# An attention and expert layer on eight cores: value groups, first loads, down order and gathers rearranged

**Trace summary.** One profiled execution on the slowest core, in us unless ns is written; L12 is line 12 of the kernel. 1 busy time (PEld: TensorE's weight loads), 2 busy tenths in 40 slices (PEclk: granted clock), 3 DMA queues, 4 the chain that ended last, 5 costly groups with the idle time before them and its releaser, 6 DMA issues.

```text
span 1497.8 us, 23864 instructions; the slowest of 8 cores (1441.3 to 1497.8 us)
## 1 busy us (share of the span) xinstructions
PE 1182.5 (79%) x7067; PEld 695.0 (46%) x7146; DVE 668.2 (45%) x1671; ACT 710.0 (47%) x1117; POOL 322.5 (22%) x307
## 2 busy tenths in 40 slices
PE   4569778897889869888373887898888688788795
PEld 1234424453345423344142664665665465565562
DVE  5443445434461332401346355455464445544645
ACT  0124434565567666688020454544554445445533
POOL 1000030002000020000300234435434334444433
PEclk9789989998999988999675898999999899999997
DMA  9454362325122135000811206106227622751221
GB/s 198 127 123 118 116 146 56 94 55 179 44 85 51 27 120 174 25 15 8 272 44 30 91 29 238 43 25 236 59 87 278 228 80 76 254 197 50 77 79 61
DMA packets 80243, 160.85 MB, mean 107 GB/s; under 512 B 33531, under 2 KB 51164, under 8 KB 75896
## 3 DMA queue, kind: packets, MB, share of 16 engines
q0 software_dynamic: 38816, 85.19, 18.7%
q1 hardware_dynamic: 41158, 74.12, 16.2%
q10 hardware_dynamic: 146, 0.01, 0.0%
HBM read 228.01 MB, written 60.83 MB: 193 GB/s over the span
## 4 chain that ended last, share of the span: by engine, by line
PE 40%; DVE 21%; issue 13%; DMA 9%; ACT 6%; SPq 5%; another core or an unknown queue 4%; DVEq 1%; POOL 1%; ACTq 0%; POOLq 0%
PE pp L757 7%; PE pp L597 6%; PE pp L618 5%; PE pp L775 5%; PE pp L636 4%; DMA xg<-xb_d,ixX 4%; PE pp L657 3%; PE pp L644 3%; DVE yb L1198 3%; SPq L1394 2%; PE pp L671 2%; DVE gub L1226 2%; DVE gub L1225 2%; DVE bst L926 2%
## 5 line engine op out<-in xcount | busy, mean ns | idle before, releaser
L797 ACT ACTIVATE attAB<-pp,consts_s 128x1024 bf16<-128x1024 f32 (+1 forms) x320 | 303.2, 984 | 172.0 <-PE pp L602 99.9
L757 PE MATMUL pp<-xT,wgu_s 128*128 128x256 bf16 x2944 | 349.3, 278 | 18.5 <-issue 11.7
L757 PEld LDWEIGHTS pp<-xT,wgu_s 128*128 128x128 bf16 x2944 | 290.0, 100 | 68.9 <-issue 27.0
L775 PE MATMUL pp<-wd_s,aT 128*128 128x512 bf16 x713 | 193.2, 419 | 57.1 <-DVE aT L1229 47.6
L902 ACT ACTIVATE sgb<-pp,gsb 128x256 bf16<-128x256 f32 x184 | 88.1, 479 | 316.7 <-PE pp L757 216.0
L597 PE MATMUL pp<-qz,kT 128*128 128x512 bf16 (+3 forms) x617 | 184.8, 368 | 42.2 <-ACT attAB L797 38.3
L618 PE MATMUL pp<-attAB,vaug 128*65 128x512 bf16 (+3 forms) x640 | 185.3, 369 | 30.5 <-DVE ytst L1024 29.7
L1261 POOL TENSOR_TENSOR x1f<-x1f,bprep_s 128x1024 f32<-128x1024 f32 x16 | 39.4, 2490 | 597.3 <-DMA x1f<-x_n 597.3
L1225 DVE TENSOR_SCALAR gub<-gub 128x512 bf16<-128x512 bf16 x184 | 54.5, 296 | 249.9 <-ACT gub L906 230.8
L775 PEld LDWEIGHTS pp<-wd_s,aT 128*128 128x128 bf16 x736 | 71.4, 103 | 173.9 <-issue 119.6
L636 PE MATMUL pp<-xsl,wq 128*128 128x512 bf16 x498 | 128.2, 402 | 24.9 <-DVE vaug L979 17.3
(11 more groups left out here) (155 smaller groups left out, 1278.7 us busy)
## 6 DMA issues: line engine op xcount, KB each, us to landing
wq<-wqk SPq DMA_DIRECT2D x64, 256.0 KB, 3.0
wv_s<-wv SPq DMA_DIRECT2D x8, 1024.0 KB, 6.1
swp<-raw SPq DMA_DIRECT2D x256, 32.0 KB, 1.9
x1f<-x_n SPq DMA_DIRECT2D x16, 512.0 KB, 6.4
r_d<-x1f SPq DMA_DIRECT2D x16, 512.0 KB, 3.9
wgu_s<-wgu SPq DMA_DIRECT2D x4, 2048.0 KB, 14.0
xsl<-x_t POOLq DMA_DIRECT2D x4, 1024.0 KB, 13.1
ytsl<-ytst SPq DMA_DIRECT2D x64, 64.0 KB, 2.0
```

What stands on the lines that cost most here:

```text
L757: k = pe.matmul(bank(n % 3)[:, gu * 256:(gu + 1) * 256], w[:, at:at + 128], x[:, c * 256:(c + 1) * 256], start=(c == 0), stop=(c == NCH - 1))
L775: k = pe.matmul(P[2 + h][:, d * 512:(d + 1) * 512], a[:, hc * 256 + h * 128:hc * 256 + (h + 1) * 128], wds[s][:, hc * D + d * 512:hc * D + ...
L797: act.activation(attAB[n % NATT][:].rearrange("p (b t) -> p b t", t=512)[:, :, 0:w], P[n % 2][:].rearrange("p (b t) -> p b t", t=512)[:, : ...
```

**Old kernel.**

| what | before |
|---|---|
| median of 3 runs | 1530.1 us (1505.03 to 1570.51) |
| profiled execution, its own time | 1499.42 us |
| span of its slowest core | 1497.8 us (cores 1441.3 to 1497.8) |
| TensorE busy, matmuls | 1182.5 us (79%) |
| ScalarE busy | 710.0 us (47%) |
| VectorE busy | 668.2 us (45%) |
| GpSimd busy | 322.5 us (22%) |

**Reference program.**

```python
x = L0_attn_x
x = _layernorm(x + _L0_attn_ref(x, ...), axis=-1)
x = _layernorm(x + _L0_ffn_ref(x, ...), axis=-1)
# attention
qkv = jnp.einsum('btc,cd->btd', x, W_attn) + b_attn
q = _apply_rope(q)
k = _apply_rope(k)
att = jnp.einsum('bhqd,bhkd->bhqk', q, k) * scale
att = jax.nn.softmax(jnp.where(causal, att, -jnp.inf), axis=-1)
y = jnp.einsum('bhqk,bhkd->bhqd', att, v)
...
# experts
vals, idx = jax.lax.top_k(h @ router_w.T + router_b, TOP_K)
cw = jnp.sum(one_hot(idx, N_EXPERTS) * softmax(vals)[..., None], axis=1)
for e in range(N_EXPERTS):
    g = h @ gate_up_w[e].T + gate_up_b[e]
    a = _swiglu(g)
    out = out + (a @ down_w[e].T + down_b[e]) * cw[:, e:e + 1]
```

**Modification.**

- The first slice makes its value groups in pairs, one behind each query and key group of pairs 2, 3, 6 and 7, and no longer one behind every pair.
- Of the value tile only the column of ones is filled; the zeroes of the query tiles are written by GpSimd and not by VectorE.
- The output projection's weights are loaded by a note in slice 0 at pair 4 and no longer among the first loads.
- The down product takes chunks 0 to 5 of both row tiles first, then chunks 6 and 7 of both.
- The rows of x are gathered two blocks ahead: block 1's behind block 0's, and block q+2's in the loop behind the gather of the sums.

```diff
-    last = None
+    values = {2: (0, 1), 3: (2, 3), 6: (4, 5), 7: (6, 7)}
     for c in range(8):
-        a, b, v = step(), step(), step()
-        units[a].append(("qk", 0, 8 + c))
-        units[b].append(("qk", 0, c))
-        units[v].append(("v", 0, c % 4, c // 4))
-        if last is not None:
-            notes[b].append(("rope", 0, 8 + last))
-            notes[v].append(("rope", 0, last))
-        last = c
+        for k in range(2):
+            a = step()
+            units[a].append(("qk", 0, 8 * (1 - k) + c))
+            if c in values:
+                n = values[c][k]
+                units[step()].append(("v", 0, n % 4, n // 4))
+            if c > 0:
+                notes[a].append(("rope", 0, 8 * (1 - k) + c - 1))
         if c == 3:
-            notes[v].append(("x", 1))
+            notes[a].append(("x", 1))
...
+            if Q == 0 and c == 4:
+                notes[at[0]].append(("wproj",))
...
             if n == 0:
-                pe.wait_ge(S["qz_ok"], 1)
+                pe.wait_ge(S["qz_ok"], 2)
...
             if c == 0 and j == 0:
+                pe.wait_ge(S["ones_ok"], 1)
                 pe.wait_ge(S["v_ev"], 8 * Q + 8)
...
-            for h in range(2):
-                n = 2 * q + h
-                if n >= 2:
-                    pe.wait_ge(S["dn_ev"], n - 1)
-                for hc in range(NCH):
-                    if h == 0:
-                        pe.wait_ge(S["as_ok"], 8 * q + hc + 1)
-                    for d in range(2):
-                        k = pe.matmul(...)
-                k.then_inc(S["dn_mm"], 1)
+            for part in (range(0, 6), range(6, NCH)):
+                for h in range(2):
+                    n = 2 * q + h
+                    if n >= 2:
+                        pe.wait_ge(S["dn_ev"], n - 1)
+                    for hc in part:
+                        if h == 0:
+                            pe.wait_ge(S["as_ok"], 8 * q + hc + 1)
+                        for d in range(2):
+                            k = pe.matmul(...)
+                    if hc == NCH - 1:
+                        k.then_inc(S["dn_mm"], 1)
...
-        own.put(dve.memset(vaug[:], 1.0))
-        dve.memset(qz[0][64:128, :], 0.0)
-        dve.memset(qz[1][0:64, :], 0.0).then_inc(S["qz_ok"], 1)
+        dve.memset(vaug[:].rearrange("p (n x) -> p n x", x=66)[:, :, 64:65], 1.0).then_inc(S["ones_ok"], 1)
         dve.memset(cwT[:], 0.0).then_inc(S["zeros"], 1)
-        own.sync()
...
         load_x(0)
+        pool.memset(qz[0][64:128, :], 0.0).then_inc(S["qz_ok"], 1)
+        pool.memset(qz[1][0:64, :], 0.0).then_inc(S["qz_ok"], 1)
...
         gather_x(0)
+        gather_x(1)
...
         for q in range(NBLK):
-            if q + 1 < NBLK:
-                gather_x(q + 1)
-                if q >= 1:
-                    gather_wd(q + 1)
+            if q + 1 < NBLK and q >= 1:
+                gather_wd(q + 1)
             if q >= 1:
                 put_sums(q - 1)
                 pool.wait_ge(S["d_rs"], 32 * q)
                 gather_sum(q)
             if q + 2 < NBLK:
+                gather_x(q + 2)
                 gather_gu(q + 2, 0)
...
-        sp.dma_start(out=wproj16[:], in_=wproj_i).then_inc(S["d_wp"], 16)
...
+                elif x[0] == "wproj":
+                    sp.dma_start(out=wproj16[:], in_=wproj_i).then_inc(S["d_wp"], 16)
```

More of the change, by code:

```diff
@@ L490, in build_nc @@
         "d_xg0", "d_xg1", "d_rb0", "d_rb1", "d_rs", "d_o0", "d_o1",
-        "zeros", "init_mm", "init_ev", "qz_ok",
+        "zeros", "init_mm", "init_ev", "qz_ok", "ones_ok",
         "qk_mm", "qk_ev", "v_mm", "v_ev", "roped_q", "roped_k",
@@ L766, in pe_program @@
                 pe.wait_ge(S[f"d_wd{s}"], 16 * r)
-            for h in range(2):
-                n = 2 * q + h
-                if n >= 2:
-                    pe.wait_ge(S["dn_ev"], n - 1)
-                for hc in range(NCH):
-                    if h == 0:
-                        pe.wait_ge(S["as_ok"], 8 * q + hc + 1)
-                    for d in range(2):
[L775 to L778, removed]
-                k.then_inc(S["dn_mm"], 1)
+            for part in (range(0, 6), range(6, NCH)):
[7 more added lines that the diff above has]
+                        for d in range(2):
+                            k = pe.matmul(P[2 + h][:, d * 512:(d + 1) * 512],
+                                          a[:, hc * 256 + h * 128:hc * 256 + (h + 1) * 128],
+                                          wds[s][:, hc * D + d * 512:hc * D + (d + 1) * 512],
+                                          start=(hc == 0), stop=(hc == NCH - 1))
+                    if hc == NCH - 1:
+                        k.then_inc(S["dn_mm"], 1)
     def act_program():
@@ L1456, in sp_program @@
             sp.dma_start(out=t[:], in_=src).then_inc(S["d_const"], 16)
-        for n in range(4):
-            load_wq(n)
+        load_wq(0)
+        load_wq(1)
+        load_wq(2)
+        load_wq(3)
         load_wv(0)
```

**Forecast.** The prediction took TensorE to bound the kernel, with idle stretches at the start and in the expert blocks. Its terms, 25 + 20 + 15 = 60 us, brought 1530 to about 1470 us, range 1432 to 1505 us.

**Effect.** Faster: a run takes 4.0% less time than it did.

| what | after |
|---|---|
| median of 4 runs | 1453.7 us (1450.59 to 1477.96) |
| before, same comparison, 4 runs | 1525.8 us (1505.03 to 1570.51) |
| ratio | 0.960, 95% interval 0.947 to 0.973 |
| profiled execution, its own time | 1453.51 us |
| span of its slowest core | 1451.9 us (cores 1381.5 to 1451.9) |

The account below looks back on a forecast made before the run.

Parts of the forecast that it names:

- The start: First slice: 17.3 us behind VectorE's fill and about 8 of 21.8 us of value-weight waits go; 25 us saved.
- The down product: 23 expert blocks: chunks 6 and 7 get more time, chunk 4's wait stays; 20 of 47.6 us saved.
- The gathered rows of x: Experts' loop: gathers issued a block earlier remove waits inside it, the first stays; 15 of 25.6 us saved.
- The rival that was named: GpSimd's queue: gathers of x delay gate weights, start gives nothing; about 1556 us, slower by over 2% at 0.04.

**Why the prediction was right, and where its sum was not.**

The prediction was 1470 us, as 60 us less than 1530: 25 us from the start, 20 us from the down product, 15 us from the gathered rows. The measured 1453.7 us against 1525.8 us bears out direction and size. On every chip seen one die ends later and sets the time; it is called the later die here, the other the earlier. The main cause of the measured outcome is that TensorE starts its experts about 25 us sooner and no longer stops ahead of the last two chunks of each down product, whose matmuls then run faster: with the gathers put back and these two parts kept, the later die ends at 1446.4 us against 1475.7 us before, which is nearly all that the whole change gave that die there (1445.8 us).

That the size came out so near is in part luck. Beside seven runs of before on another chip the same change gave 1.6% (1488.0 to 1464.8 us, interval 0.6 to 2.7%), 23 us and not 60, which the prediction had called within 2%, at a chance of 0.16. The runs of before on record, 1505 to 1570 us, lie higher than that chip's median.

**The start, 25 us.** The prediction took all of the 17.3 us that TensorE waited behind VectorE's fill of the value tile, and 8 of the 21.8 us that it waited for value weights. With the first-slice part alone the experts' first matmul came 24.5 us sooner, and the kernel's dies ended 17.8 and 22.2 us sooner. The fill's wait went whole, that for value weights fell by about 12 us, and 7 to 9 us of new waits for query and key weights took part of it back. Those loads sit in one queue behind the swaps of the rotation, as the prediction said of the weight loads. SyncE's queue on core 3 after the change:

```profile
31.56 2.36 SPq L1400 DMA_DIRECT2D swp<-raw  x4
34.02 0.51 SPq L1386 DMA_DIRECT2D wq<-wqk  x1
```

It gives out one such load every 3.1 us, while TensorE needs 1.9 us for the group that uses it. The size was about right because two errors in it nearly cancel.

**The down product, 20 us.** The step was that chunks 6 and 7 get the time of twelve more matmuls while the wait at chunk 4 stays. With the new order alone the earlier die ended 18.9 us sooner, and the later die 16.6 us, from one run. The wait at chunk 4, 3.85 us in one block before, is 3.85 us in one block after; it lies behind 3.4 us of tiny VectorE operations for the moments, which come in every second block. In the blocks between, the down product now runs without a stop, or nearly.

But the prediction priced only the idle time, and there the term was wrong in kind though not in size. With the new order alone, on core 5 of the earlier die, the waits for chunks fell by 11 us and those for x grew by 8 us, so the idle time of the experts' stage fell by only about 2 us. The stage is 19.9 us shorter because the down products' matmuls behind the waits that are gone run faster: 180.4 us busy before, 160.9 us with the new order, for the same 704.

The whole change shows the same. On that core the waits for chunks hardly fell (35.2 to 34.0 us) and those for x fell by 16 us, yet its experts' stage lost 42.9 us. The stage before and after (window; us; busy time of TensorE, weight loads, VectorE, ScalarE and GpSimd; granted clock, DMA share, GB/s):

```profile
832.00:1430.60 598.60, 533.28 (x4000) 383.72 (x4001) 321.52 (x890) 314.43 (x658) 257.77 (x256) 0.93 0.40 139
```

```profile
799.60:1355.30 555.70, 513.16 (x4000) 381.00 (x4000) 310.61 (x873) 312.33 (x650) 253.92 (x251) 0.96 0.44 150
```

The same 4000 matmuls are busy 20.1 us less, and the granted clock over the stage rises from 0.93 to 0.96; the other 22.8 us are idle time. By these rounded figures the clock makes about 17 of the 20.1 us (an estimate: 533.28 us times 1 - 0.93/0.96). So a wait was paid for twice here, once while TensorE stood still and again while the matmuls behind it ran at the lower clock.

**The gathered rows of x, 15 us: the step that failed.** The waits for x were counted as time saved. They did go, from 18 to 26 us to 1 to 2 us on the later die. But with the gathers alone on the kernel before, that die ended where it had (1476.9 us both), and when they were taken out of the changed kernel its median grew by 0.6 us and the kernel's by 6.0 us. The single runs lie up to 14 us apart, so a few us may be theirs, but by the two comparisons together not the 15. On its slowest core 27.7 us of waits for x turned into 12.3 us more of waiting for VectorE's chunks, 2.7 us more of issue, 4.2 us more of waiting for ScalarE and 5.3 us more of busy time. The earlier die gains 29.5 us by the gathers ahead, nearly twice the term, but in the changed kernel it ends 66.5 us ahead of the later one anyway. So the sum of 60 us is the earlier die's (63.5 us) rather than the later one's (29.9 us, where both were measured again beside seven runs of before). The comparison on record, 72 us between the medians and a ratio of 0.960 (0.947 to 0.973), does not show that.

**The rival that was named.** Gathers of x ahead of the gate weights would have made those weights late and the kernel slower, at about 1556 us. No wait of TensorE for gate weights shows on any core of the changed kernel, and on the earlier die there are no unexplained waits either behind which one could hide, so it did not happen there; the later die did not end later than before.

What remains open is what the issue waits are, in which the profile shows nothing that TensorE waited for. In the changed kernel they stand ahead of gate-up matmuls of one die alone, 19 to 32 us a core, and leaving out the weight traffic of the experts' loop left 16 to 27 us of them. Why the later die pays back at the chunks and in issue what it saves on x was not isolated: that a wait for x lets VectorE and the supply of instructions catch up is only argued.

**What to carry to other kernels.**

Before a wait is counted as saved, look at what else stands just behind it on the same engine: of two waits in a loop, the one taken away can go to the other, as it did here, and only the pair shows what it was worth. Price a wait on TensorE by its idle time and by the slower matmuls behind it. Read the cores of both dies: the die that sets the time can refuse a gain that the other one takes in full.

**What the runs showed of the hardware that was not expected.**

**One die of a chip stalled where the other did not.** The changed kernel's stage of experts took 597 to 613 us on cores 0 to 3 and 548 to 556 us on cores 4 to 7 in the runs on record, and 545 to 552 us on cores 0 to 3 and 606 to 624 us on cores 4 to 7 on the other chip. The same core numbers with the same data changed places, so it is not the routing. TensorE's timeline of the changed kernel on core 3 in the runs on record, in a gate-up product behind a down product:

```profile
1166.35 0.27 PE L761 MATMUL pp<-xT,wgu_s 128*128 128x256 bf16 x1 [1.80 <-issue]
1168.53 0.37 PE L761 MATMUL pp<-xT,wgu_s 128*128 128x256 bf16 x1 [1.92 <-issue]
```

Single matmuls start 1 to 2 us apart there with nothing that the profile shows to wait for, and the cores of the earlier die show none of it in the changed kernel. Of the 31.6 us of such waits on core 3, 25.5 us lie inside a group of 16 matmuls, where the program waits for nothing either. The Trainium skill, in "Runtime: NRT & Kernel Launch", section "Instruction fetch mechanics", says that each engine's instructions are streamed from memory in blocks and that crossing a block is mostly hidden. If these are waits for instructions, that does not hold on this die; no run here shows that they are. The profile counts the same 64 instruction transfers (1.05 MB) on core 3 and on core 4 of the earlier die.

The profile also has fewer records of finished transfers where the stalls are: 10,848 to 11,077 a core on cores 0 to 3 of the changed kernel, 12,929 to 12,936 on cores 4 to 7. With the gathers alone on the kernel before, cores 4 and 5 of the earlier die had 12,296 and 12,418 such records and 11.2 and 6.3 us of these waits, cores 6 and 7 had 12,936 and 12,935 and none, and the four ended at 1449.4, 1460.5, 1422.0 and 1424.8 us. So the stalls are not tied to one die for good; whether the recording itself makes them, or both have one cause, was not tested.

**The clock behind a wait.** Before the change core 3 waited 9.39 us for x, and in the 8 us behind it the granted clock was 0.66, beside 1.00 in a later stretch (window; us; busy time of TensorE, weight loads, VectorE, ScalarE and GpSimd; granted clock, DMA share, GB/s):

```profile
1173.00:1181.00 8.00, 7.91 (x53) 6.28 (x54) 2.81 (x14) 3.30 (x7) 1.04 (x1) 0.66 0.49 187
...
1225.00:1233.00 8.00, 8.00 (x83) 7.26 (x82) 6.85 (x16) 5.74 (x14) 2.01 (x2) 1.00 0.09 33
```

The 48 gate-up matmuls behind that wait took 7.60 us, 48 behind no wait 5.40 us. The Trainium skill, in "TensorE: Matmul & The Clock Gate", section "What's actually happening", gives an idle array half the clock, 1.2 GHz in place of 2.4 GHz, until it has been busy again; the trace agrees, with a mean of 0.66 in the stretch behind the wait and 1.00 in a stretch of the same stage that follows a busy one.
